# A written-out order for the first seven steps and the tail of a convolution block on eight cores

## The edit

The loop over s keeps its body but runs from 8 to 29. What lies before and behind it is written out, instruction by instruction, on every engine. The small parameters come packed in one tensor, loaded with w_in from ScalarE's queue, and x is loaded first on SyncE's. The block matrices are built from an already split weight, in two parts (4 on VectorE, 2 on GpSimd), where before 3 were built on VectorE, copied on ScalarE and subtracted on GpSimd. Squares of fronts 1 and 2 and the factor of front 3 get other tiles. Rows of b alternate between two banks up to row 14. GpSimd's low parts of y for front 0 and of xn for front 3 go to VectorE. In the tail z of the last two pairs is moved into y0, its last half is issued from ScalarE, each of the last four rows has its own bank, and the z half is multiplied first.

```diff
     def out_bank(n):
+        last = (p_o[:, :], p_b[:, :], p_c[:, 0, :], p_c[:, 1, :])
+        if n >= ROWS * (PAIRS - PLAIN):
+            return last[n - ROWS * (PAIRS - PLAIN)]
         return (p_b if n > TWO_OUT and n % 2 else p_o)[:, :]
+
+    def b_bank(n):
+        return (p_o if n < B_ALT and n % 2 else p_b)[:, :]
+
+    def a_half(m, h, r):
+        return 0 if m == 0 and h == 1 else r
 
     def tap_runs(m, kh):
 
...
+        def z_home(m):
+            return y0[:, m % 2, :, :, :].rearrange("p r t j -> p (r t) j") if m >= PAIRS - PLAIN else z0[:, m % 2, :, :]
...
+        def squares(m):
+            home = {1: z0[:, 1, :, :].rearrange("p c t -> p (c t)"), 2: rinv_b[:, :]}.get(m, xsq[:, :])
+            return home[:, first_token(m):]
+
+        def factor(m):
+            home = z0[:, 1, :, :].rearrange("p c t -> p (c t)") if m == DIRECT + 1 else rinv_b[:, :]
             return home[:, first_token(m):]
...
             load(0)
-            for dst, src in ((win, w_in_t), (g_sb[:, :], g_norm), (bin_sb[:, :], b_in)):
-                sp.dma_start(dst, src).then_inc(win_loaded, 16)
             load(1)
             load(2)
-            for dst, src in ((wdw[:, :], w_dw), (wblk[:, :, :], w_blk), (bdw_sb[:, :], b_dw), (bblk[:, :], b_blk),
-                             (wout[:, :, :], w_out_t), (bout_sb[:, :], b_out)):
-                sp.dma_start(dst, src).then_inc(weights_loaded, 16)
+            load(4)
             load(3)
+            load(5)
             gather_ms(2)
             send_rinv(2)
-            load(4)
             gather_ms(3)
             spread_rinv(2)
             move_y(0)
+            gather_ms(4)
             send_rinv(3)
+            load(6)
             spread_rinv(3)
-            for s in range(1, FRONTS):
-                if s == 1:
-                    move_y(1)
+            gather_ms(5)
+            send_rinv(4)
+            move_y(1)
+            spread_rinv(4)
+            move_y(2)
+            send_rinv(5)
+            load(7)
+            load_wout()
+            spread_rinv(5)
+            move_y(3)
+            gather_ms(6)
+            load(8)
...
+            move_z(PAIRS - 5, 0)
+            store(PAIRS - 7, 0)
+            store(PAIRS - 8, 1)
+            move_z(PAIRS - 6, 1)
+            move_z(PAIRS - 5, 1)
+            move_y(PAIRS - 1)
+            store(PAIRS - 6, 0)
+            move_z(PAIRS - 4, 0)
+            move_y(PAIRS)
+            move_z(PAIRS - 3, 0)
+            store(PAIRS - 5, 0)
+            move_z(PAIRS - 4, 1)
             move_z(PAIRS - 3, 1)
             move_z(PAIRS - 2, 0)
+            store(PAIRS - 6, 1)
             move_z(PAIRS - 1, 0)
             move_z(PAIRS - 2, 1)
-            move_z(PAIRS - 1, 1)
-            for m in range(PAIRS - 4, PAIRS):
-                store(m, 0)
-                store(m, 1)
+            store(PAIRS - 7, 1)
+            store(PAIRS - 5, 1)
+            store(PAIRS - 3, 1)
+            store(PAIRS - 4, 1)
+            store(PAIRS - 4, 0)
+            store(PAIRS - 3, 0)
+            store(PAIRS - 2, 0)
+            store(PAIRS - 2, 1)
+            store(PAIRS - 1, 0)
+            store(PAIRS - 1, 1)
...
-            def blocks_low(dp):
-                pool.wait_ge(blocks_hi_ready, dp + 1)
-                nc.gpsimd.tensor_tensor(block_lo[:, :, dp, :, :].rearrange("p g d m -> p g (d m)"),
-                                        raw_block(dp).rearrange("p (g m) -> p g m", g=G),
-                                        block_hi[:, :, dp, :, :].rearrange("p g d m -> p g (d m)").bitcast(fp32),
-                                        ALU.subtract).then_inc(blocks_ready, 1)
+            def build_low(dp):
+                pool.wait_ge(split_ready, 1)
+                nc.gpsimd.tensor_tensor(block_of(block_lo, dp), eyes, spread_of(wblk_lo[:, :], dp), ALU.mult
+                                        ).then_inc(blocks_lo_ready, 1)
...
+            def move_z(m, half):
+                act.wait_ge(zb_ready, TILES * (G * (m // QUAD) + (half + 1) * G // 2))
+                act.wait_ge(y_moved, Y_MOVES * (FRONTS - m % 2))
+                for at in range(POS):
+                    place = POS * (m % QUAD) + at
+                    nc.scalar.dma_start(z_home(m)[K * half:K * (half + 1), at, :], zb[place * Q:(place + 1) * Q, half, :, :, :]
+                                        ).then_inc(z_moved[half][m % 2], 16)
...
+            nc.scalar.dma_start(par[:, :], params).then_inc(params_loaded, 16)
+            nc.scalar.dma_start(win, w_in_t).then_inc(win_loaded, 16)
...
+            silu_taps(PAIRS - 3)
+            silu_block(UNITS_OF_CONV - 4)
+            s1_high(PAIRS - 3)
             z0_high(PAIRS - 4)
-            silu_block(UNITS_OF_CONV - 4)
+            silu_block(UNITS_OF_CONV - 3)
             first_tap(PAIRS - 1)
-            silu_taps(PAIRS - 2)
-            silu_block(UNITS_OF_CONV - 3)
-            s1_high(PAIRS - 3)
             silu_block(UNITS_OF_CONV - 2)
             z0_high(PAIRS - 3)
             silu_block(UNITS_OF_CONV - 1)
+            move_z(PAIRS - 1, 1)
+            silu_taps(PAIRS - 2)
             silu_taps(PAIRS - 1)
 
         @blk.vector
...
+            def split_blocks():
+                dve.wait_ge(params_loaded, 16)
+                link(nc.vector.tensor_copy(wblk_hi[:, :], wblk))
+                nc.vector.tensor_tensor(wblk_lo[:, :], wblk, wblk_hi[:, :].bitcast(fp32), ALU.subtract
+                                        ).then_inc(split_ready, 1)
+
+            def build_high(dp):
                 dve.wait_ge(zeroed, TILES * POS + 1)
-                dve.wait_ge(weights_loaded, 16 * LOADS)
-                places = G * 2 * QUAD * POS
-                nc.vector.tensor_tensor(raw_block(dp).rearrange("p (w c) -> p w c", c=Q),
-                                        eye[:, :].unsqueeze(1).to_broadcast([128, places, Q]),
-                                        wblk[:, dp, :].unsqueeze(2).to_broadcast([128, places, Q]), ALU.mult
-                                        ).then_inc(built, 1)
+                dve.wait_ge(split_ready, 1)
+                nc.vector.tensor_tensor(block_of(block_hi, dp), eyes, spread_of(wblk_hi[:, :].bitcast(fp32), dp), ALU.mult
+                                        ).then_inc(blocks_hi_ready, 1)
...
             direct_mean(0)
+            split_blocks()
             prepare_weights()
+            build_high(0)
             direct_diagonals(0)
             direct_mean(1)
+            mean_squares(2)
+            build_low(2)
+            direct_diagonals(1)
             normalise(0)
-            mean_squares(2)
             xn_low(0)
-            direct_diagonals(1)
-            build_blocks(0)
+            mean_squares(3)
             normalise(1)
-            mean_squares(3)
+            mean_squares(4)
+            xn_low(1)
             gate0(0)
-            xn_low(1)
-            build_blocks(1)
             gate1(0)
             normalise(2)
+            build_high(1)
             gate0(1)
-            prepare_wout()
+            block_low(0)
             xn_low(2)
             gate1(1)
-            mean_squares(4)
-            build_blocks(2)
-            for s in range(1, FRONTS):
-                if s >= 2:
-                    gate1(s)
+            build_high(2)
+            tap(0, 0)
+            tap(0, 1)
+            gate0(2)
...
+            def bank_free(n):
+                if n == TWO_OUT + 1:
+                    pe.wait_ge(tanh_ready, b_rows_to(FRONTS, 0))
+                elif n >= ROWS * (PAIRS - 1):
+                    pe.wait_ge(zb_ready, TILES * (UNITS_OF_CONV - 1))
+                elif n >= 1:
+                    pe.wait_ge(o_ready, n if n <= TWO_OUT else n - 1)
+
             def project_s1(m, r):
                 if not valid(m, PAIRS):
                     return
                 n = ROWS * m + r
                 if n == 0:
                     pe.wait_ge(wout_ready, 1)
-                plain = m >= PAIRS - PLAIN
-                pe.wait_ge(*((z1_ready, m + 1) if plain else (s1_lo_ready, m + 1)))
-                if n == TWO_OUT + 1:
-                    pe.wait_ge(tanh_ready, b_rows_to(FRONTS, 0))
-                elif n >= 1:
-                    pe.wait_ge(o_ready, n if n <= TWO_OUT else n - 1)
+                    pe.wait_ge(tanh_ready, B_ALT)
                 bank = out_bank(n)
-                if plain:
-                    nc.tensor.matmul(bank, wout[:, 1, :], s1[:, m % 2, r, :, :], start=True, stop=False)
-                    return
+                if m >= PAIRS - PLAIN:
+                    pe.wait_ge(z1_ready, m + 1)
+                    nc.tensor.matmul(bank, wout[:, 1, :], s1[:, m % 2, r, :, :], start=False, stop=True
+                                     ).then_inc(p_o_ready, 1)
+                    return
+                pe.wait_ge(s1_lo_ready, m + 1)
+                bank_free(n)
                 for w, z in ((wout_lo, s1_hi), (wout_hi, s1_hi), (wout_hi, s1_lo)):
```

(289 more changed lines are left out.)

362 lines of the change are left out of this document (262 added, 100 removed).

## The program it belongs to

```python
y = x * rsqrt(mean(x**2, channels) + EPS) * g_norm          # x: (4, 128, 128, 512)
a, b = split(w_in @ y + b_in)                               # 256 channels each
y = a * sigmoid(b)
y = silu(depthwise_conv_3x3(y, w_dw) + b_dw)                # causal along the last axis
out = x + w_out @ y + b_out
```

## The kernel as it stood

| | us |
|---|---|
| median of 3 runs | 522.55 (522.0 to 523.71) |
| the profiled execution: its own time | 523.83 |
| its span on the slowest core (8 cores: 516.8 to 522.0) | 522.0 |
| TensorE busy | 483.2 (93%) |
| VectorE busy | 470.0 (90%) |
| ScalarE busy | 441.4 (85%) |
| GpSimd busy | 421.9 (81%) |

### Its profile

How to read it: one execution, slowest core, us unless ns; L and a number is a source line. 1 busy time by engine, 2 the same in 40 slices (tenths; PEclk the granted TensorE clock), 3 DMA queues, 4 the chain that set the end, 5 groups by cost and what they waited for, 6 DMA issues and landing times.

```text
span 522.0 us, 10494 instructions; the slowest of 8 cores (516.8 to 522.0 us)
## 1 busy us (share of the span) xinstructions
PE 483.2 (93%) x3738; PEld 363.6 (70%) x3738; DVE 470.0 (90%) x467; ACT 441.4 (85%) x590; POOL 421.9 (81%) x207
## 2 busy tenths in 40 slices
PE   2965888999999999999999999999999999999766
PEld 2433566777777777777777777778777777777642
DVE  3483799999999999999999999999999999999883
ACT  2466789999999999999999999999999999887530
POOL 2357966999999999999998999999999999875530
PEclk9996999999999999999999999999999999999997
DMA  6153346666767787677777667757786676654445
GB/s 179 40 142 96 99 132 164 161 178 194 194 165 189 169 195 185 183 198 188 175 196 193 187 171 193 189 154 191 195 202 179 183 194 155 158 126 109 108 66 183
DMA packets 67823, 85.61 MB, mean 164 GB/s; under 512 B 17724, under 2 KB 51260, under 8 KB 67772
## 3 DMA queue, kind: packets, MB, share of 16 engines
q1 hardware_dynamic: 67772, 84.94, 62.0%
HBM read 33.80 MB, written 16.90 MB: 97 GB/s over the span
## 4 chain that ended last, share of the span: by engine, by line
PE 73%; DVE 11%; issue 3%; ACT 3%; SPq 1%; POOL 0%; DMA 0%; POOLq 0%; ACTq 0%; DVEq 0%
PE p_c L881 23%; PE p_b L799 15%; PE p_a L799 15%; PE p_o L917 7%; PE p_o L903 7%; DVE p_tap L725 7%; PE p_c L812 3%; DVE y L692 1%; SPq L268 1%; DVE z L725 1%; ACT sig L450 1%; DVE xr L738 1%; PE p_o L912 1%; DVE y L707 1%; PE p_b L900 0%
## 5 line engine op out<-in xcount | busy, mean ns | idle before, releaser
L725 DVE SCALAR_TENSOR_TENSOR p_tap<-y,wdw,p_tap 128x1024 f32<-128x1024 f32 (+1 forms) x244 | 290.5, 1198 | 6.5 <-ACT p_tap L499 1.8
L881 PE MATMUL p_c<-yb_hi,block_lo 64*128 64x256 f32 x744 | 112.1, 295 | 0.9 <-issue 0.9
L881 PE MATMUL p_c<-yb_lo,block_hi 64*128 64x256 f32 x744 | 105.9, 278 | 0.0
L881 PE MATMUL p_c<-yb_hi,block_hi 64*128 64x256 f32 x744 | 105.8, 278 | 0.0
L450 ACT ACTIVATE sig<-p_b,bin_half 128x512 f32<-128x512 f32 x130 | 88.9, 684 | 19.2 <-PE p_b L799 15.6
L372 POOL TENSOR_TENSOR yb_lo<-yb,yb_hi 128x1024 fp32r<-128x1024 f32 x33 | 73.4, 2223 | 23.6 <-ACT yb_hi L466 23.5
L380 POOL TENSOR_TENSOR s_lo<-s,s_hi 128x1024 fp32r<-128x1024 f32 x30 | 72.5, 2418 | 22.7 <-ACT s_hi L519 22.7
L881 PEld LDWEIGHTS p_c<-yb_hi,block_lo 64*128 64x128 f32 x744 | 71.2, 185 | 23.9 <-issue 22.7
L357 POOL TENSOR_TENSOR xn<-xr,rinv_b 128x1024 f32<-128x1024 f32 x30 | 72.4, 2412 | 10.6 <-DMA rinv_b<-rinv_dram 9.1
L458 ACT ACTIVATE sig<-sig,half 128x1024 f32<-128x1024 f32 (+1 forms) x66 | 75.3, 1140 | 0.1
L364 POOL TENSOR_TENSOR xn_lo<-xn,xn_hi 128x1024 fp32r<-128x1024 f32 x30 | 72.4, 2413 | 1.6 <-ACT xn_hi L440 1.6
(11 more groups left out here) (108 smaller groups left out, 920.7 us busy)
## 6 DMA issues: line engine op xcount, KB each, us to landing
yb<-y SPq DMA_DIRECT2D x132, 128.0 KB, 4.3
xr<-x SPq DMA_DIRECT2D x32, 512.0 KB, 5.1
z<-zb SPq DMA_DIRECT2D x256, 64.0 KB, 2.5
out<-xr SPq DMA_DIRECT2D x64, 256.0 KB, 3.2
rinv_b<-rinv_dram SPq DMA_DIRECT2D x31, 512.0 KB, 5.1
ms_sb<-ms_row SPq DMA_DIRECT2D x31, 4.0 KB
rinv_dram<-rinv SPq DMA_DIRECT2D x31, 4.0 KB, 1.9
xr<-x SPq DMA_DIRECT2D x1, 256.0 KB, 3.2
```

What stands on the lines that cost most here:

```text
L725: last = nc.vector.scalar_tensor_tensor(out=after[:, r:r + n, :], in0=y1[:, at:at + n, kw:kw + T], scalar=wdw[:, kh * KW + kw:kh * KW + kw ...
L881: last = nc.tensor.matmul(conv_bank(u, t), w[rows, g, dp, dj, :], v[rows, (QUAD * k + dp) % BLOCK_SLOTS, g, dj:dj + TB], start=i == 0, sto ...
```

## Timing with the edit

Run time went down by 3.0%.

The changed kernel takes 507.1 us (median of 4 runs, 505.44 to 508.1) where the kernel before takes 522.27 (521.54 to 523.71): a ratio of 0.9703, with a 95% interval of 0.9669 to 0.9737. That is 15.2 us less. In a few executions the cores of one die show a lower granted clock and the time is some per cent longer; every kernel time here is the median of the other executions.

The account below looks back on a forecast made before the run. The prediction took TensorE to set the pace mid-run, with VectorE right behind. From 522.5 us it subtracted 13 for the head and 7.5 for the tail, giving 502 us, range 495 to 510.

Parts of the forecast that it names:

- 13 us from the head: Head: x first, earlier sums of fronts 2 to 4 and own homes for factors start the first tap earlier; 13 us kept.
- 7.5 from the tail: Tail: y0 as home and a bank per row let z halves be multiplied before the last taps end; 7.5 us.
- x first ends ScalarE's wait: Head: ScalarE stands still 5.33 us until x of front 1 lands behind the weights; the change puts x first.
- TensorE sets the pace in the loop: Loop: TensorE is busy without a gap from 200 to 300 us, so the head's gain is carried to the end.
- VectorE's first tap: Head: it starts only at 57.74 us before the change and was estimated to start some 18 us earlier.
- a discount for the other engines: Head: VectorE takes over about 4 us, and TensorE, ScalarE and GpSimd must deliver sooner; 13 us kept of some 18.
- The part behind the last tap: Tail: after taps ending near 507, silu (1.2), two or three matmuls (0.86 each), add (0.75), store (2.5): 514 to 515.
- VectorE's lost waits: Tail: VectorE loses its 2.33 us wait and part of another, so taps end near 507 instead of 510.42.
- The forecast's way to the other side: Head and tail: engines wait at the loop's seam, head clock stays low, tail's order saves nothing: 532 us; slower 0.03.

## Looking back

### Why the prediction was right, and where its terms were off

The forecast was 502 us, 13 us from the head and 7.5 from the tail; the kernel takes 507.1 and the gain is 15.2 us. The mechanism was right in the main: a lead at the head that the loop carries, and a shorter tail. One step, that x first ends ScalarE's wait, was wrong. Both terms were too large, together by 5.3 us, and the wide range (495 to 510) holds the result in spite of that.

The main cause is the order of the first steps. With the changed head and the old tail the kernel took 0.9777 of the time before, 11.7 us less (of 525.74, on another chip). With the order of before put back in the head, and the other parts of the change kept, the gain fell to 8.6 us, of which the tail alone gives 5.7. The other parts of the head (the loads, the new homes, the split blocks, the second bank) so give 8.6 - 5.7 = 2.9 us together, and the order, on top of them, 11.7 - 2.9 = 8.8 us. Against the changed kernel's own ratio (0.9703, from its own chip) it is 7.0 us. This order includes two low parts that move from GpSimd to VectorE, and the new homes and banks may be what makes it possible; neither was tried by itself.

It works by what TensorE waits for. Up to its first convolution TensorE has the same 140 matmuls in all three kernels (means of eight cores): the kernel before waits for 23.1 us and computes for 38.9, the one with the order of before and the rest changed waits for 23.2 and computes for 35.7, and the changed one waits for 17.3 and computes for 34.4. So the other parts saved only busy time, and the order took the waits away. With the order of before and the rest changed, TensorE stood for 4.4 to 7.1 us ahead of its first convolution, since the low part that it needs was behind another front's work in GpSimd's list. The kernel before has other waits in its place: two of 2.6 to 4.1 us, ended by ScalarE, the second behind a copy of block matrices.

That TensorE sets the pace in the loop, and a lead at its start is carried to the end, was right. It was busy for 100 us from 200 to 300 us before and after, and the lead of 10.5 us at the sixth pair (mean of eight cores) is still 9.0 at pair 28. Two losses lie in between. All eight cores lose 1.4 to 1.5 us at pair 28, where the written-out tail takes over from the loop; with the old tail they do not. And TensorE stands still for 1.94 us between 300 and 400 us on the slowest core and for 1.70 on one more, where the slowest core had no gap before. The forecast had neither. What caused the gap was not tried.

One step that failed in size is the head's term of 13 us; it was worth 10.5 to 11.7. It began with VectorE's first tap, which was to start 18 us earlier; it starts 20.9 us earlier on the slowest cores, and the first pair ends 16.9 us earlier in the mean. But that is not the lead that counts. TensorE's first convolution starts 10.3 us earlier (62.0 to 51.7), and at the sixth pair VectorE's lead is 10.5. In the 75 us between the two pairs TensorE has, on the slowest cores, one convolution (36 matmuls, 2.4 us) and ten matmuls of projection (2.3 us) more to do than in the 70 us before, as it had been behind with them, and it waits for 0.9 us longer. VectorE's surplus is given back as waits. When five of the first pair's taps were cut to 16 columns, VectorE had about 6 us less to do and the kernel was no faster (0.9714 against 0.9703). The forecast did take a discount for the other engines; it should have read the lead from TensorE.

That loading x ahead of the weights ends ScalarE's wait for front 1 was wrong. The wait of 5.33 us (4.7 in the mean) was real, but with x first it is still 3.6 us, and the squares of front 1 start only 1.05 us earlier. With the weights in front again they start 0.2 us later, and the kernel took 0.9681 of the time before, no more than with x first (0.9703). The squares of front 2 gained more, 4.1 us (14.56 to 10.44): before, they waited for 3.7 us on TensorE to free the tile of the squares, and now they have one of their own.

The tail's term of 7.5 us was too large by about as much as the head's. The part behind the last tap shrank as forecast: z of the last pairs is multiplied in its own banks before, and silu, four matmuls in 2.0 us, the add and the store take 7.9 us from the start of the last tap, against 12.0 before. That is 4.1 us. VectorE's lost waits gave 2.5 us, where 3.4 were forecast. Less the 1.4 lost at the seam with the loop, for which the forecast had no term, this leaves 5.2, and with the changed tail alone the kernel was 5.7 us faster (0.9891).

The forecast's way to the other side was a clock that stays low and engines that wait for each other at the seam. It came true only for those 1.4 us. The mean granted clock from 20 to 60 us went from 0.84 to 1.00 on seven of eight cores, and 4.5 us of TensorE's 10.3 us at the first convolution are matmuls that no longer run at the lower clock. Yet the clock by itself is not the gain: with the two longest waits of the kernel before filled by idle matmuls its clock was 0.97 there, and it was only 0.9 us faster (0.9982). With the order of before left as it was, the first convolution then started only 1.0 us earlier (61.0).

### What to carry to other kernels

Measure the lead of a shorter prologue on the engine that paces the loop, at its first instruction of the steady kind; another engine's earlier start may be slack, as 16.9 us of VectorE's became 10.5 here. With in-order engines the order of the first steps can be worth more than faster loads or more buffers (7.0 to 8.8 us against 2.9 here): look for an instruction that stands in the pacing engine's list ahead of ready work and waits for something late in another engine's list. In the tail, give each of the last outputs its own bank and do first the half that doesn't hang on the slowest engine. And when an experiment moves a load, look in its trace how far the data really moved.

### What the runs showed of the hardware

VectorE's subtractions of two SBUF tensors take far longer in the head of the kernel before than alone. The timelines of its core 2 show GpSimd first, then VectorE:

```profile
34.44 2.18 POOL L372 TENSOR_TENSOR yb_lo<-yb,yb_hi 128x1024 fp32r<-128x1024 f32 x1 [4.97 <-ACT yb_hi L466]
36.58 2.58 POOL L393 TENSOR_TENSOR block_lo<-zb,block_hi 128x1024 fp32r<-128x1024 f32 x1
```

```profile
34.56 2.35 DVE L624 TENSOR_TENSOR wout_lo<-wout,wout_hi 128x256 fp32r<-128x256 f32 x1
36.83 3.41 DVE L652 TENSOR_TENSOR xn_lo<-xn,xn_hi 128x1024 fp32r<-128x1024 f32 x1
```

In the changed kernel (core 6) the same two operations are these. GpSimd is silent beside the first, and beside the second it starts an instruction 0.05 us later:

```profile
33.30 1.22 DVE L907 TENSOR_TENSOR xn_lo<-xn,xn_hi 128x1024 fp32r<-128x1024 f32 x1
...
58.37 0.43 DVE L872 TENSOR_TENSOR wout_lo<-wout,wout_hi 128x256 fp32r<-128x256 f32 x1
```

The first of the long ones ends 0.29 us behind GpSimd's first, the second 1.08 us behind GpSimd's second. Together they take 4.1 us more than alone. The same happens once more on that core of the changed kernel, where GpSimd's subtraction ends at 42.88 and VectorE's 1.07 us behind it:

```profile
40.69 2.19 POOL L460 TENSOR_TENSOR yb_lo<-yb,yb_hi 128x1024 fp32r<-128x1024 f32 x1 [1.44 <-ACT yb_hi L589]
```

```profile
41.79 2.16 DVE L907 TENSOR_TENSOR xn_lo<-xn,xn_hi 128x1024 fp32r<-128x1024 f32 x1
```

In the kernel before GpSimd waits for the long xn_lo for 1.22 us ahead of its normalisation of front 3. TensorE's projection of front 2 needs it too, but starts at 40.81, behind other matmuls and 0.57 us after it is there. With the order of before and all else changed the long ones come back, with 2.30 and 2.88 us on the chain. The Trainium skill, "GPSIMD Engine Reference", section "Key points", says that GpSimd shares its SBUF interfaces with VectorE and contends with VectorE instructions that have two SBUF inputs; the traces agree. How much of the order's gain this is was not measured by itself.

TensorE's clock falls behind its own waits. In the kernel before it is granted 1.00 until 35 us on core 2. From 35 to 40 us, behind a wait of 3.13 us, the mean is 0.72. From 45 to 50 us, behind a wait of 3.88 us and five microseconds in which TensorE was busy for 1.77, it is 0.50, the lower of its two levels (1.2 of 2.4 GHz). The Trainium skill, "TensorE: Matmul & The Clock Gate", section "What's actually happening", has the throttled state as the default, which activity releases; the run with filled waits agrees, with 1.00 from 40 to 45 us in place of 0.84. It also shows that a low clock can cost little where other engines set the pace: the mean of 0.84 over 40 us, against 0.97 with the waits filled, was worth 0.9 us of the total. In the run with the order of before it cost more, as the first convolution itself fell on the low clock and took 3.83 to 4.21 us instead of 2.4.
